# The order of SyncE's queue within a pair of heads: skewed stores ahead of the high transpose, skewed loads between the high and the low one

## The chip, the cores and the metric

The kernel runs on one core of a Trainium2 chip. The metric is the device time of one execution in microseconds. Three runs of the kernel before gave 1781.9, 1781.53 and 1777.4 us; their median is 1781.53 us.

## What is computed

The reference is one layer of a perceiver: cross attention of 64 queries per batch element (16 batch elements, 16 heads of 64) to a context of 1601 tokens, then self attention, then a mixture of 8 experts. The change lies in the cross attention alone. The first 77 context tokens are text, the next 16 an image, the last 1508 audio; each has its own softmax:

```python
q = _heads(x @ Wq)
k, v = _heads(ctx_t @ Wk), _heads(ctx_t @ Wv)
sim = jnp.einsum('bihd,bjhd->bhij', q, k) * SCALE
dist = jnp.clip(jnp.arange(TEXT)[None, :] - jnp.arange(nq)[:, None], -MAXREL, MAXREL) + MAXREL
sim = sim + jnp.einsum('bihd,ijd->bhij', q, rel_k[dist]) * SCALE
attn = jax.nn.softmax(sim, axis=-1)
out = jnp.einsum('bhij,bjhd->bihd', attn, v) + jnp.einsum('bhij,ijd->bihd', attn, rel_v[dist])
out = out + stream(Wk_ip, Wv_ip, ctx_i) * (jnp.tanh(alpha) + 1.0)
out = out + stream(Wk_ap, Wv_ap, ctx_a) * (jnp.tanh(beta) + 1.0)
out = out.reshape(b, nq, INNER) @ Wo + bo
```

The text needs a bias by relative position, clipped to 33 values. Moving between "by relative position" and "by key" shifts each query's row by one more place than the row above, which is what the word skewed means below.

## The kernel before

The program has six phases one after another; the cross attention (`cross_attention`) takes from about 195 to 1425 us. It loops over 16 batch elements ("batches", 0 to 15), and in each over 8 pairs of heads (`p`, 0 to 7); `r = 8 b + p` counts pairs through. All numbers are carried as a high and a low float16 part, and a product is three matmuls (`mm3`, lines 51 to 53).

**Audio.** For each pair PE computes scores `S` against the turned context, DVE takes the maximum, ACT the exponential (`prob`, line 1016) and its high part (`prob_h`, 1024), POOL the low part (`prob_l`, 797). SyncE (SP) then issues two DMA transposes, `turn_prob`: the high one when `psplit_hi` tells that ACT is done and `u_ready` that PE has finished with the buffer (line 715), the low one when `psplit_lo` tells that POOL is done (717). PE multiplies the result, `probT`, with the context (`prob_ctx`, writing `U_bank`). There are two buffers of `prob_h`, `prob_l` and `probT`; SP's pair `p` turns the probabilities of pair `r + 2`, which PE multiplies two pairs later. Within a pair PE goes: first third of `prob_ctx`, the fold for the next batch, the other two thirds, the text's step, then the scores of pair `r + 3`.

**Text and image** go once a batch, in two halves of 4 pairs, spread over the pairs:

- pairs 0 and 1: PE computes the text's scores of half 0 and 1, ACT copies them (1064), POOL widens the rows (`rel_ext`), SP stores them to memory (`store_scores`, line 682) and reads them back skewed (`load_scores`, two DMAs of line 691 into `rel_q`);
- pairs 2 and 3: POOL adds `rel_q` (`add_relative`, line 820); pairs 3 and 4: POOL subtracts the maximum (812, 813) and ACT takes the exponential of `tprob` (1078);
- pairs 4 and 5: POOL scales to weights (828, 829; `tp_ready`), SP stores them (`store_probs`, line 696) and reads them back skewed (`load_probs`, two DMAs of line 706 into `tprob`);
- pairs 6 and 7: PE, after `prob_ctx` of that pair, turns the weights of half 0 and 1 (`turn_text`, line 920), waiting for `pb_loaded`, the landing of the reads.

Every reading back waits on SP for the landing of its store (`ext_stored`, `p_stored`). The order on ACT is fixed too: at the end of pair 3 and 4 the text's exponential stands before the audio's exponential of the next pair, and PE's scores wait for that one, because `S` has one buffer.

**SP's queue** is one engine's program: an instruction that waits holds all behind it. Besides the above it issues the turning of the next batch's context (`turn_ctx`, two transposes of line 725 a piece), loads of the text's `V_b` (pair 1), `KT_b` and `q_diag` (pair 2) and, in pair 5, of the context two batches on (`ctx_nat`, line 448, 1408 KB). All of it goes through one hardware queue, q1.

Of the kernel before, what the change touches and what calls it, by code (L numbers as in the profile page):

```python
# [563 lines left out]
def cross_attention(nc, m, scr, OT, audio, rel, queries, context, ident):  # L564
# [57 lines left out]
    csplit_hi, csplit_lo = m.sem("csplit_hi"), m.sem("csplit_lo")  # L622
    ta_ready, tc_ready, td_ready = m.sem("text_scores_ready"), m.sem("tprob_turned"), m.sem("text_values_ready")
# [10 lines left out]
    REL1 = REL0 + NREL  # L634
    LAST = B * PAIRS
    SCORES_AT, MAX_AT, SUMS_AT, TURN_AT = (0, 1), (3, 4), (4, 5), (6, 7)
    HALVES = (slice(0, 768), slice(768, AUD))

    def rows_of(c):
# [5 lines left out]
    def batches(eng, body):  # L645
        for b in range(B):
            body(b, b % 2, min(2, B - 1 - b))


    def pieces_at(r):  # L650

        b, p = divmod(r, PAIRS)
        if b >= B - 1:
            return 1 - b % 2, b + 1, ()
        first = (0, 1) if b else ()
        return 1 - b % 2, b + 1, (first, (2,) if b else (0, 1, 2), (3,), (4,), (5,), (), (), ())[p]
# [3 lines left out]
    @block.sync  # L660
    def _(sp):
        def flat(t, offset, n):

            whole = t.rearrange(" ".join("abcd"[:len(t.shape)]) + " -> (" + " ".join("abcd"[:len(t.shape)]) + ")")
            return whole[bass.ds(offset, n)]

        def load_kt(at):
            sp.dma_start(KTb[:, :, :, :].rearrange("p s m j -> p (s m j)"),
                         flat(scr["kt"], at, P * KT_ROW).rearrange("(p f) -> p f", p=P)).then_inc(kt_loaded, 16)

        def load_v(text_at, image_at):
            v = Vb[:, :, :].rearrange("j s n -> j (s n)")
            sp.dma_start(v[0:TXT, :], flat(scr["v"], text_at, TXT * V_ROW).rearrange("(j f) -> j f", j=TXT)).then_inc(v_loaded, 16)
            sp.dma_start(v[TXT:TI, :], flat(scr["v"], image_at, IMG * V_ROW).rearrange("(j f) -> j f", j=IMG)).then_inc(v_loaded, 16)

        V_ROW, KT_ROW = 2 * INNER, 2 * PAIRS * TI
        V_IMG = B * TXT * V_ROW
        NAT0 = TI * D
        def store_scores(b, half):

            sp.wait_ge(ext_ready, 2 * (2 * b + half + 1))
            sp.dma_start(scr["skew_r"][b, half], ext[half][:, :, :].rearrange("q m x -> q (m x)")).then_inc(ext_stored, 16)

        def load_scores(b, half):

            sp.wait_ge(ext_stored, 16 * (2 * b + half + 1))
            rows = scr["skew_r"][b, half]
            for e in range(2):
                skewed = bass.AP(tensor=rows.tensor, offset=rows.offset + e * NQ * 4 * EXT + NQ - 1,
                                 ap=[[4 * EXT - 1, NQ], [EXT, 4], [1, TXT]])  # L690
                sp.dma_start(Rq[half][e * NQ:(e + 1) * NQ, :, :], skewed).then_inc(r_loaded[half], 16)

        def store_probs(b, half):

            sp.wait_ge(tp_ready, 2 * (2 * b + half + 1))
            sp.dma_start(scr["skew_p"][(b % 2) * 2 + half].rearrange("q (m x) -> q m x", m=4)[:, :, MAXREL:MAXREL + TXT],
                         tprob[half][:, :, 0:TXT]).then_inc(p_stored, 16)

        def load_probs(b, half):

            sp.wait_ge(p_stored, 16 * (2 * b + half + 1))
            rows = scr["skew_p"][(b % 2) * 2 + half]
            for e in range(2):
                skewed = bass.AP(tensor=rows.tensor, offset=rows.offset + e * NQ * 4 * PAD + 1,
                                 ap=[[4 * PAD + 1, NQ], [PAD, 4], [1, NREL - 2]])
                sp.dma_start(tprob[half][e * NQ:(e + 1) * NQ, :, TI + 1:KV - 1], skewed).then_inc(pb_loaded[half], 16)

        def turn_prob(r):

            if r == 0:  # L710
                sp.wait_ge(pad_zeroed, 4)
            if r >= 2:
                sp.wait_ge(u_ready, r - 1)
            sp.wait_ge(psplit_hi, 2 * (r + 1))
            sp.dma_start_transpose(PT[r % 2][0][:, :, :], prob_s[r % 2][0][:, :]).then_inc(pt_loaded[r % 2], 16)
            sp.wait_ge(psplit_lo, 2 * (r + 1))
            sp.dma_start_transpose(PT[r % 2][1][:, :, :], prob_s[r % 2][1][:, :]).then_inc(pt_loaded[r % 2], 16)

        def turn_ctx(b, j):

            if b == 0 and j == 0:
                sp.wait_ge(ctx_pad_zeroed, 4)
            sp.wait_ge(csplit_lo, b * NPREP + j + 1)
            for s in range(2):
                sp.dma_start_transpose(ctxT[b % 2][s][:, 2 * j:2 * j + 2, :, :].rearrange("d c k j -> d (c k) j"),
                                       ctx_s[b % 2][s][:, 2 * j:2 * j + 2, :].rearrange("j c d -> j (c d)")).then_inc(ctxt_loaded[j // 2], 16)

        for j in range(NPREP):
            turn_ctx(0, j)
        sp.dma_start(Vb[TI:KV, :, :].rearrange("j s n -> j (s n)"), scr["relv"]).then_inc(relv_loaded, 16)  # L730
        load_kt(0)
        load_v(0, V_IMG)
        sp.wait_ge(csplit_lo, NPREP)
        context.load(sp, NAT0 + CTX * D, NAT0 + (CTX + MAIN) * D)
        turn_prob(0)
        turn_prob(1)

        def body(b, parity, left):

            nat_at = (b * (CTX * D) + (NAT0 + 2 * CTX * D))  # L740
            nat_tail_at = (b * (CTX * D) + (NAT0 + 2 * CTX * D + MAIN * D))
            kt_at = (b * (P * KT_ROW) + P * KT_ROW)
            vt_at = b * (TXT * V_ROW)
            vi_at = b * (IMG * V_ROW) + V_IMG
            prepared = (b + 2) * NPREP
            for p in range(PAIRS):
                r = b * 8 + p
                if r + 2 < LAST:
                    turn_prob(r + 2)
                for j in pieces_at(r)[2]:  # L750
                    turn_ctx(b + 1, j)
                if p == 0:
                    store_scores(b, 0)
                elif p == 1:
                    load_scores(b, 0)
                    store_scores(b, 1)
                    if b:
                        sp.wait_ge(td_ready, 2 * b)
                        load_v(vt_at, vi_at)
                elif p == 2:  # L760
                    load_scores(b, 1)
                    if left:
                        sp.wait_ge(ta_ready, 2 * b + 2)
                        load_kt(kt_at)
                    if left > 1:
                        queries.load(sp, b + 2)
                elif p == 4:
                    store_probs(b, 0)
                elif p == 5:
                    load_probs(b, 0)  # L770
                    store_probs(b, 1)
                    if left > 1:
                        sp.wait_ge(csplit_lo, prepared)
                        context.load(sp, nat_at, nat_tail_at)
                elif p == 6:
                    load_probs(b, 1)

        batches(sp, body)

    @block.gpsimd  # L780
    def _(pool):
# [9 lines left out]
        def prob_lo(r):  # L791
            if r >= 2:
                pool.wait_ge(pt_loaded[r % 2], 32 * (r // 2))
            hi, lo = prob_s[r % 2]
            for n, c in enumerate(HALVES):
                pool.wait_ge(psplit_hi, 2 * r + n + 1)
# [214 lines left out]
    def _(act):  # L1011
# [7 lines left out]
        def prob_hi(r):  # L1019
            act.wait_ge(prob_ready, r + 1)  # L1020
            if r >= 2:
                act.wait_ge(pt_loaded[r % 2], 32 * (r // 2))
            for c in HALVES:
                act.activation(prob_s[r % 2][0][:, c], prob[:, c], ACT.Copy).then_inc(psplit_hi, 1)  # L1024
# [1108 lines left out]
```

## Time and profile before

| | |
|---|---|
| median of 3 runs | 1781.53 us |
| the profiled execution, its own time | 1786.75 us |
| its span, first to last instruction | 1784.9 us |
| mean granted TensorE clock over the span | 0.946 |
| PE busy | 1602.3 us, 90% of the span |
| DVE, ACT, POOL busy | 57%, 44%, 39% |
| queue q1 | 631143 packets, 63.2% of the 16 DMA engines' span |

Time is in microseconds from the first instruction. An engine's busy share is a mean over six phases. Of SP the profile shows the issue of each DMA, from the moment its waits have ended; how long the issue takes is not how long the transfer takes, which is told by "issue to landing". Matmul ends are modelled. A granted clock of 1.00 is 2.4 GHz, 0.50 is 1.2 GHz, and a value between them is a mean over time.

### The profile page before, as it was taken

How to read it: one execution, taken by the hardware profiler on the slowest of the kernel's cores; microseconds unless marked ns; L12 is line 12 of the kernel's file. 1: busy time of each engine (PE TensorE's matmuls, PEld its weight loads, DVE VectorE, ACT ScalarE, POOL GpSimd, SP SyncE). 2: the span in 40 equal slices, each digit the busy share in tenths (PEclk: the TensorE clock that was granted, in tenths of full speed). 3: DMA queues.
4: the chain of work that ended last, by engine and by line, in shares of the span. 5: the costliest groups of instructions: out<-in, count | busy, mean ns of one | idle time of the engine just before them, and what ended most of it. 6: DMA issues, size and time to landing. Idle time of an engine off the chain costs nothing. (4 is left out here: it accounts for less than half of the span.)

```text
span 1784.9 us, 32891 instructions
## 1 busy us (share of the span) xinstructions
PE 1602.3 (90%) x13085; PEld 1119.4 (63%) x13085; DVE 1020.3 (57%) x2370; ACT 777.5 (44%) x1322; POOL 687.3 (39%) x613
## 2 busy tenths in 40 slices
PE   0993899999999999999999999999999858889997
PEld 0652567677777777677676767777777644553544
DVE  2553355655655555565565556555554456855886
ACT  1842444444444444444444444444444322444432
POOL 0303353543535444353534445353444415410232
PEclk7995899999999999999999999999999978987999
DMA  4386697877879778798977889787886510020110
GB/s 125 147 249 171 146 177 125 169 147 146 163 141 182 139 146 152 141 164 151 180 131 145 158 146 166 142 177 130 154 158 119 86 45 13 2 72 18 54 36 24
DMA packets 631296, 229.23 MB, mean 128 GB/s; under 512 B 594617, under 2 KB 617349, under 8 KB 628839
## 3 DMA queue, kind: packets, MB, share of 16 engines
q1 hardware_dynamic: 631143, 227.12, 63.2%
q8 instruction: 104, 1.70, 0.4%
q14 instruction: 49, 0.40, 0.1%
HBM read 68.63 MB, written 32.58 MB: 57 GB/s over the span
## 5 line engine op out<-in xcount | busy, mean ns | idle before, releaser
L797 POOL TENSOR_TENSOR prob_l<-prob,prob_h 128x768 f16<-128x768 f32 (+1 forms) x256 | 408.6, 1618 | 663.0 <-ACT prob_h L1024 663.0
L51 PE MATMUL U_bank<-ctx_h,probT_h 128*128 128x256 f16 (+1 forms) x1536 | 420.0, 273 | 0.4 <-DMA probT_l<-prob_l 0.4
L53 PE MATMUL U_bank<-ctx_h,probT_l 128*128 128x256 f16 (+1 forms) x1536 | 419.5, 273 | 0.0
L52 PE MATMUL U_bank<-ctx_l,probT_h 128*128 128x256 f16 (+1 forms) x1536 | 419.4, 273 | 0.0
L1086 DVE TENSOR_REDUCE maxes<-S 128x1 f32<-128x512 f32 (+1 forms) x384 | 261.8, 682 | 217.7 <-PE S L53 217.4
L51 PE MATMUL S<-ctxT_h,q_fold_h 128*128 128x512 f16 (+2 forms) x1024 | 327.2, 329 | 23.2 <-ACT prob L1016 10.3
L52 PE MATMUL S<-ctxT_l,q_fold_h 128*128 128x512 f16 (+2 forms) x1024 | 336.2, 328 | 0.0
L1016 ACT ACTIVATE prob<-S,negmax 128x1508 f32<-128x1508 f32 x128 | 193.7, 1513 | 318.8 <-DVE negmax L1091 318.6
L53 PE MATMUL S<-ctxT_h,q_fold_l 128*128 128x512 f16 (+2 forms) x1024 | 316.3, 328 | 0.0
L1024 ACT ACTIVATE prob_h<-prob 128x768 f16<-128x768 f32 (+1 forms) x256 | 198.4, 829 | 0.2
L53 PEld LDWEIGHTS U_bank<-ctx_h,probT_l 128*128 128x128 f16 (+1 forms) x1536 | 150.2, 98 | 18.2
L51 PEld LDWEIGHTS U_bank<-ctx_h,probT_h 128*128 128x128 f16 (+1 forms) x1536 | 150.4, 98 | 15.6 <-DMA probT_l<-prob_l 0.6
L52 PEld LDWEIGHTS U_bank<-ctx_l,probT_h 128*128 128x128 f16 (+1 forms) x1536 | 150.6, 98 | 14.9
L53 PEld LDWEIGHTS S<-ctxT_h,q_fold_l 128*128 128x128 f16 x1024 | 101.1, 99 | 80.9 <-issue 6.3
L51 PEld LDWEIGHTS S<-ctxT_h,q_fold_h 128*128 128x128 f16 x1024 | 101.0, 99 | 80.4 <-issue 24.5
L52 PEld LDWEIGHTS S<-ctxT_l,q_fold_h 128*128 128x128 f16 x1024 | 101.2, 99 | 51.6 <-issue 3.4
L1102 DVE TENSOR_SCALAR u_sb<-U_bank,rden,gains 128x256 f32<-128x256 f32 x128 | 69.6, 544 | 97.6 <-PE U_bank L53 96.7
L58 ACT ACTIVATE uT_h<-M 128x256 f16<-128x256 f32 x128 | 49.0, 383 | 144.4 <-PE M L883 144.4
L63 DVE SCALAR_TENSOR_TENSOR q_fold_l<-M,q_fold_h 128x256 f16<-128x256 f32 x126 | 53.2, 424 | 100.0 <-ACT q_fold_h L58 99.8
L1753 POOL TENSOR_TENSOR acc<-acc,tb 128x1024 f32<-128x1024 f32 x16 | 37.7, 2354 | 157.0 <-DVE tb L2060 157.0
L1109 DVE SCALAR_TENSOR_TENSOR OT<-M,OT 64x64 f32<-64x64 f32 (+1 forms) x320 | 82.2, 257 | 17.0 <-PE M L53 14.8
L1078 ACT ACTIVATE tprob<-tprob 128x372 f32<-128x372 f32 x32 | 16.5, 517 | 138.3 <-POOL tprob L813 138.3
(353 smaller groups left out, 3063.8 us busy)
## 6 DMA issues: line engine op xcount, KB each, us to landing
ctx_nat<-in_ctx SPq DMA_DIRECT2D x16, 1408.0 KB
skew_score_scratch<-rel_ext SPq DMA_DIRECT2D x32, 280.0 KB, 2.7
expert_f<-in_w SPq DMA_DIRECT2D x24, 256.0 KB, 3.5
kt_scratch<-KT SPq DMA_DIRECT2D x4, 1488.0 KB, 11.7
KT_b<-kt_scratch SPq DMA_DIRECT2D x16, 372.0 KB, 3.8
v_scratch<-v_out SPq DMA_DIRECT2D x11, 512.0 KB, 4.6
V_b<-v_scratch SPq DMA_DIRECT2D x16, 308.0 KB
rel_q<-skew_score_scratch SPq DMA_DIRECT2D x64, 77.0 KB, 2.4
```

The source lines that it names most:

```text
L51: pe.matmul(out, lh, rh, start=first, stop=False)
L52: pe.matmul(out, lh, rl, start=False, stop=False)
L53: return pe.matmul(out, ll, rh, start=False, stop=last)
L58: return act.activation(hi, src, ACT.Copy, scale=scale)
L63: return dve.scalar_tensor_tensor(out=lo, in0=src, scalar=scale, in1=hi, op0=ALU.mult, op1=ALU.subtract)
L797: pool.tensor_tensor(lo[:, c], prob[:, c], hi[:, c], ALU.subtract).then_inc(psplit_lo, 1)
L1016: act.activation(prob[:, :], S[:, :, :].rearrange("p n f -> p (n f)")[:, 0:AUD], ACT.Exp, bias=negmax[:, 0:1], scale=1 / (SA * SA), accum_ ...
L1024: act.activation(prob_s[r % 2][0][:, c], prob[:, c], ACT.Copy).then_inc(psplit_hi, 1)
L1086: dve.tensor_reduce(maxes[:, n:n + 1], S[:, n, 0:width(n)], X, ALU.max).then_inc(maxes_ready, 1)
L1102: dve.tensor_scalar(u_sb[:, :], Ub[:, 0:D], rden[:, 0:1], gains[:, 1:2], ALU.mult, ALU.mult).then_inc(u_normed, 1)
L1109: ins = dve.scalar_tensor_tensor(out=dst, in0=src[h, :, h], scalar=scale, in1=dst, op0=ALU.mult, op1=ALU.add)
L1753: pool.tensor_tensor(at, at, tb[half][:, :, :], ALU.add).then_inc(acc_ready, 1)
```

## The change

Only SP's program is altered; the other engines' programs, the semaphores and the amounts moved are the same. `turn_prob` is cut into `turn_high` and `turn_low`. In each pair SP now issues: the skewed store, if the pair has one; the high transpose; the skewed read of that same half; the low transpose; the context's transposes; the ordinary loads. Stores and reads of the scores stand in pairs 1 and 2, those of the weights in pairs 5 and 6.

```diff
+    SKEW_SCORES_AT, SKEW_PROBS_AT = (1, 2), (5, 6)
...
-        def turn_prob(r):
+        def turn_high(r):
...
             sp.wait_ge(psplit_hi, 2 * (r + 1))
             sp.dma_start_transpose(PT[r % 2][0][:, :, :], prob_s[r % 2][0][:, :]).then_inc(pt_loaded[r % 2], 16)
+
+        def turn_low(r):
+
             sp.wait_ge(psplit_lo, 2 * (r + 1))
             sp.dma_start_transpose(PT[r % 2][1][:, :, :], prob_s[r % 2][1][:, :]).then_inc(pt_loaded[r % 2], 16)
...
+                if p in SKEW_SCORES_AT:
+                    store_scores(b, SKEW_SCORES_AT.index(p))
+                if p in SKEW_PROBS_AT:
+                    store_probs(b, SKEW_PROBS_AT.index(p))
                 if r + 2 < LAST:
-                    turn_prob(r + 2)
+                    turn_high(r + 2)
+                if p in SKEW_SCORES_AT:
+                    load_scores(b, SKEW_SCORES_AT.index(p))
+                if p in SKEW_PROBS_AT:
+                    load_probs(b, SKEW_PROBS_AT.index(p))
+                if r + 2 < LAST:
+                    turn_low(r + 2)
                 for j in pieces_at(r)[2]:
                     turn_ctx(b + 1, j)
-                if p == 0:
-                    store_scores(b, 0)
-                elif p == 1:
-                    load_scores(b, 0)
-                    store_scores(b, 1)
-                    if b:
-                        sp.wait_ge(td_ready, 2 * b)
-                        load_v(vt_at, vi_at)
-                elif p == 2:
-                    load_scores(b, 1)
...
-                elif p == 4:
-                    store_probs(b, 0)
-                elif p == 5:
-                    load_probs(b, 0)
-                    store_probs(b, 1)
...
-                elif p == 6:
-                    load_probs(b, 1)
+                if p == 1 and b:
+                    sp.wait_ge(td_ready, 2 * b)
+                    load_v(vt_at, vi_at)
...
+                if p == 5 and left > 1:
+                    sp.wait_ge(csplit_lo, prepared)
+                    context.load(sp, nat_at, nat_tail_at)
```

SP's queue in batch 1, from the reading of half 0's scores (`rel_q`) to that of half 1's, before; `probT` are the two transposes, `ctxT` the context's:

```order
L691 DMA rel_q<-skew_score_scratch 64x4x77 x2
L682 DMA skew_score_scratch<-rel_ext 128x560
L673 DMA V_b<-v_scratch 77x2048
L674 DMA V_b<-v_scratch 16x2048
L715 DMA_TRANSPOSE probT_h<-prob_h 128x12x128
L717 DMA_TRANSPOSE probT_l<-prob_l 128x12x128
L725 DMA_TRANSPOSE ctxT_h<-ctx_h 128x4x128
L725 DMA_TRANSPOSE ctxT_l<-ctx_l 128x4x128
L691 DMA rel_q<-skew_score_scratch 64x4x77 x2
```

The same stretch now:

```order
L692 DMA rel_q<-skew_score_scratch 64x4x77 x2
L721 DMA_TRANSPOSE probT_l<-prob_l 128x12x128
L729 DMA_TRANSPOSE ctxT_h<-ctx_h 128x4x128
L729 DMA_TRANSPOSE ctxT_l<-ctx_l 128x4x128
L674 DMA V_b<-v_scratch 77x2048
L675 DMA V_b<-v_scratch 16x2048
L683 DMA skew_score_scratch<-rel_ext 128x560
L716 DMA_TRANSPOSE probT_h<-prob_h 128x12x128
L692 DMA rel_q<-skew_score_scratch 64x4x77 x2
```

Each reading has moved ahead of a low transpose and two context transposes; between half 1's store and its reading stands one high transpose, where four transposes and two loads stood.

SP's queue in batch 1, from half 0's store of weights (`tprob`) at the turn from pair 4 to 5 to half 1's reading in pair 6, before:

```order
L696 DMA skew_prob_scratch<-tprob 512x1x77
L715 DMA_TRANSPOSE probT_h<-prob_h 128x12x128
L717 DMA_TRANSPOSE probT_l<-prob_l 128x12x128
L706 DMA tprob<-skew_prob_scratch 64x4x31 x2
L696 DMA skew_prob_scratch<-tprob 512x1x77
L448 DMA ctx_nat<-in_ctx 128x2816
L449 DMA ctx_nat<-in_ctx 100x256
L715 DMA_TRANSPOSE probT_h<-prob_h 128x12x128
L717 DMA_TRANSPOSE probT_l<-prob_l 128x12x128
L706 DMA tprob<-skew_prob_scratch 64x4x31 x2
```

And now:

```order
L697 DMA skew_prob_scratch<-tprob 512x1x77
L716 DMA_TRANSPOSE probT_h<-prob_h 128x12x128
L707 DMA tprob<-skew_prob_scratch 64x4x31 x2
L721 DMA_TRANSPOSE probT_l<-prob_l 128x12x128
L448 DMA ctx_nat<-in_ctx 128x2816
L449 DMA ctx_nat<-in_ctx 100x256
L697 DMA skew_prob_scratch<-tprob 512x1x77
L716 DMA_TRANSPOSE probT_h<-prob_h 128x12x128
L707 DMA tprob<-skew_prob_scratch 64x4x31 x2
L721 DMA_TRANSPOSE probT_l<-prob_l 128x12x128
```

Both readings have moved ahead of their pair's low transpose, and half 1's store has moved from ahead of the context load to behind it.

## Rows read from the trace of the kernel before

A window of a pair runs from PE's first `prob_ctx` matmul of that pair to the first of the next; a window of a batch from that of its pair 0. Batch 15, the last, is in no window.

**Rows 1.** Windows, batches 0-14: start:end, length, busy (instructions) by engine, PEclk, DMA share, GB/s

```profile
1285.73:1359.26 73.53, 73.53 (x676) 55.21 (x674) 44.11 (x115) 35.11 (x61) 34.71 (x32) 1.00 0.77 135
sum 1160.68, PE 1119.37 PEld 833.62 DVE 666.67 ACT 542.36 POOL 523.59; mean PE 74.62 PEld 55.57 DVE 44.44 ACT 36.16 POOL 34.91
```

**Rows 2.** Waits of PE in the attention stage: us in total, times, longest

```profile
PE M L920 <- issue: 32.6, 21, 2.8
PE S L51 <- ACT prob L1016: 7.5, 7, 2.9
...
PE U_bank L51 <- DMA probT_l<-prob_l: 0.4, 1, 0.4
```

**Rows 3.** Windows of pairs 4 and 5 together, batches 0 to 13

```profile
623.49:640.80 17.31, 17.31 (x153) 12.91 (x151) 11.94 (x35) 8.33 (x14) 10.59 (x12) 1.00 0.90 151
...
sum 260.12, PE 249.56 PEld 178.53 DVE 175.01 ACT 115.18 POOL 163.07; mean PE 17.83 PEld 12.75 DVE 12.50 ACT 8.23 POOL 11.65
```

**Rows 4.** Windows of pair 6, batches 0 to 13

```profile
sum 136.57, PE 129.65 PEld 95.91 DVE 78.01 ACT 60.22 POOL 72.08; mean PE 9.26 PEld 6.85 DVE 5.57 ACT 4.30 POOL 5.15
```

**Rows 5.** Windows of pair 7, batches 0 to 13

```profile
650.59:664.22 13.63, 11.62 (x94) 8.30 (x92) 5.60 (x14) 5.34 (x9) 3.19 (x2) 0.87 0.68 135
...
sum 174.50, PE 150.67 PEld 111.15 DVE 78.69 ACT 74.73 POOL 44.60; mean PE 10.76 PEld 7.94 DVE 5.62 ACT 5.34 POOL 3.19
```

**Rows 6.** Timelines, batch 6, pairs 3-4: start, us, engine line, [idle before <-releaser]

```profile
701.97 0.78 POOL L820 TENSOR_TENSOR tprob<-tprob,rel_q 128x308 f32<-128x308 f32 x1 [2.28 <-DMA rel_q<-skew_score_scratch]
...
704.06 0.52 ACT L1078 ACTIVATE tprob<-tprob 128x372 f32<-128x372 f32 x1 [4.62 <-POOL tprob L813]
...
706.22 0.38 PE L51 MATMUL S<-ctxT_h,q_fold_h 128*128 128x512 f16 x1 [0.67 <-ACT prob L1016]
```

**Rows 7.** Timeline of SP's queue, batch 6, pair 2

```profile
690.25 2.23 SPq L715 DMA_TRANSPOSE probT_h<-prob_h  x1
...
697.98 2.06 SPq L691 DMA_DIRECT2D rel_q<-skew_score_scratch  x2
```

**Rows 8.** Timeline of SP's queue, batch 5, pairs 5 and 6

```profile
637.49 0.60 SPq L696 DMA_DIRECT2D skew_prob_scratch<-tprob  x1
638.19 2.65 SPq L715 DMA_TRANSPOSE probT_h<-prob_h  x1
640.88 1.44 SPq L717 DMA_TRANSPOSE probT_l<-prob_l  x1
642.36 1.62 SPq L706 DMA_DIRECT2D tprob<-skew_prob_scratch  x2
644.03 0.61 SPq L696 DMA_DIRECT2D skew_prob_scratch<-tprob  x1
644.68 0.63 SPq L448 DMA_DIRECT2D ctx_nat<-in_ctx  x1
...
645.84 3.70 SPq L715 DMA_TRANSPOSE probT_h<-prob_h  x1
649.59 3.29 SPq L717 DMA_TRANSPOSE probT_l<-prob_l  x1
652.92 1.26 SPq L706 DMA_DIRECT2D tprob<-skew_prob_scratch  x2
```

**Rows 9.** Timeline of PE, batch 5, pair 7: the turn of the second half

```profile
657.03 0.63 PE L920 MATMUL M<-ident,tprob 128*126 128x128 f32 x4 [2.02 <-issue]
```

**Rows 10.** Line L696 (stores of the weights), from issue to landing

```profile
DMA to landing us min/median/max: 2.5/2.9/4.3
```

**Rows 11.** Issue at 645.84 of L715 alone, to landing

```profile
DMA to landing us min/median/max: 7.7/7.7/7.7
```

**Rows 12.** DMA issues by line: count, KB each, median us to landing

```profile
probT_h<-prob_h SPq DMA_TRANSPOSE x128, 4.1
...
tprob<-skew_prob_scratch SPq DMA_DIRECT2D x64, 31.0 KB, 2.6
```

**Rows 13.** Waits of SP's queue over the whole span

```profile
SPq L714 <- ACT prob_h L1024: 169.6, 43, 10.0
```

More of the change, by code:

```diff
@@ L734, in _ @@
         context.load(sp, NAT0 + CTX * D, NAT0 + (CTX + MAIN) * D)
-        turn_prob(0)
-        turn_prob(1)
+        for r in range(2):
+            turn_high(r)
+            turn_low(r)
         def body(b, parity, left):
@@ L747, in body @@
                 r = b * 8 + p
+                if p in SKEW_SCORES_AT:
+                    store_scores(b, SKEW_SCORES_AT.index(p))
+                if p in SKEW_PROBS_AT:
+                    store_probs(b, SKEW_PROBS_AT.index(p))
                 if r + 2 < LAST:
-                    turn_prob(r + 2)
+                    turn_high(r + 2)
[5 more added lines that the diff above has]
+                    turn_low(r + 2)
                 for j in pieces_at(r)[2]:
                     turn_ctx(b + 1, j)
-                if p == 0:
-                    store_scores(b, 0)
-                elif p == 1:
-                    load_scores(b, 0)
-                    store_scores(b, 1)
-                    if b:
-                        sp.wait_ge(td_ready, 2 * b)
-                        load_v(vt_at, vi_at)
-                elif p == 2:
-                    load_scores(b, 1)
[L762 to L766, printed above, removed]
-                elif p == 4:
-                    store_probs(b, 0)
-                elif p == 5:
-                    load_probs(b, 0)
-                    store_probs(b, 1)
-                    if left > 1:
-                        sp.wait_ge(csplit_lo, prepared)
-                        context.load(sp, nat_at, nat_tail_at)
-                elif p == 6:
-                    load_probs(b, 1)
+                if p == 1 and b:
+                    sp.wait_ge(td_ready, 2 * b)
+                    load_v(vt_at, vi_at)
+                if p == 2 and left:
+                    sp.wait_ge(ta_ready, 2 * b + 2)
+                    load_kt(kt_at)
+                if p == 2 and left > 1:
+                    queries.load(sp, b + 2)
+                if p == 5 and left > 1:
+                    sp.wait_ge(csplit_lo, prepared)
+                    context.load(sp, nat_at, nat_tail_at)
         batches(sp, body)
```

## The prediction

> **What bounds the kernel now.** First I cut the cross attention into batches and read the windows [rows 1]. Batch 14, which loads no context for a later batch, takes 73.53 us, and PE is busy in all of it. The fifteen windows sum to 1160.68 us, so batches 0 to 13 take 1087.2 us, 57.7 us more than fourteen times 73.53. PE sets the pace, and what can be won lies in the stretches where it stands still. Cut by pair, pairs 0 to 3 hold nothing (they are not shown). Pairs 4 and 5 together take 17.31 us where PE never stops (batch 5) and 260.12 us over fourteen batches: 260.12 - 14 x 17.31 = 17.8 us too much [rows 3]. Pair 6: 136.57 - 129.65 busy = 6.9 us [rows 4]. Pair 7: in batch 5 PE is busy for 11.62 us at a mean granted clock of 0.87; the 0.13 that is missing of 13.63 us is 1.8 us of work at 1.2 instead of 2.4 GHz, so the work itself is 9.85 us. 174.50 - 14 x 9.85 = 36.6 us too much [rows 5]. Together 61.3 us, near the 57.7 of the batches; I take the parts.
>
> Next, who is waited for. PE's longest total is 32.6 us in 21 waits at line 920, the turning of the text's weights [rows 2]. The view names "issue" there; but in batch 5 the turn starts at 657.03, after 2.02 us of standing still, and the second of the two skewed reads, issued about 0.65 us after 652.92, lands 2.6 us later by the median, at 656.2, and in this trace behind two transposes [rows 8, 9, 12]. I take the landing as the releaser. Pairs 4 and 5 have another chain [rows 6]: POOL waits 2.28 us at line 820 until the scores' skewed read of half 1 lands, ACT waits 4.62 us for POOL before the text's exponential at 704.06, and PE's scores wait 0.67 us at 706.22 for the audio's exponential that ACT could only start after it. So both chains begin at a skewed read that SP issued late.
>
> **Scores, halves 0 and 1 (pairs 1 and 2).** In batch 6 the high transpose of pair 2 went out at 690.25 and took 2.23 us to issue; the read followed at 697.98 [rows 7]. Half 1's store will stand just ahead of that high transpose, at about 689.6 (0.65 us before it). Its landing I take from the stores of the weights, 2.9 us, at most 4.3 [rows 10]: 692.5 to 693.9. The read then goes out 4.1 to 5.5 us earlier than before. POOL's wait was 2.28 us, so it would be gone with 2 us to spare. Half 0's read moves up too, but nobody waits for it. The 17.8 us come back: **-17.8**.
>
> The price: SP is now held between the high and the low transpose until the store has landed. The high one's issue ends at 692.48, so the hold is 0 to 1.4 us; twice a batch, at most 2.8. All that SP issues next, the context's transposes, `KT_b`, `q_diag` and the transposes of pair 3, goes later by that. What hides it: PE waited for a low transpose only once in the stage, 0.4 us [rows 2], so there is some slack, though pair 5 comes sooner than before; and transposes issued into a fuller queue take longer to issue (3.29 us against 1.44, [rows 8]), so part of a hold is given back. Ends: 0 and 14 x 2.8 = 39 us. I take 0.25 us a batch, near the lower end because of that single 0.4: **+3.5**.
>
> **Weights, half 0 (pair 5).** Store and high transpose stay. In batch 5 the read went out at 642.36; it can go once the high one is out (640.84) and the store, issued at 637.49, has landed: 640.4 by the median, 641.8 at the worst [rows 8, 10]. That is 0.6 to 1.5 us earlier, and pair 6 lost 6.9 / 14 = 0.5 us on average. **-6**; ends -6.9 and -3.
>
> **Weights, half 1 (pair 6).** Here the store goes from ahead of the context load to behind it. In batch 5, with half 0's read at 640.85 to 641.8, its 1.62 us of issue and 1.44 for the low transpose, the context load goes out at 643.9 to 644.9 (before: 644.68), and the store about 1.1 us later, at 645.0 to 646.0. The high transpose issued just behind the context load took 7.7 us to land instead of the median 4.1 [rows 11, 12], so the load costs what follows it some 3.6 us; the store lands at 645.0 + 2.9 + 3.6 = 651.5 to 652.5. The read is then issued, hardly sooner than 652.92 [rows 8]; but only the high transpose is ahead of it, the low one no longer. Taking 0.65 us to its second part and 2.6 to land, PE could turn at 654.8 to 655.9 instead of 657.03. It was ready at 657.03 - 2.02 = 655.0. So 0 to 0.9 us of the 2.02 stay here; if the landing takes what it took behind two transposes (657.03 - 652.92 = 4.1), up to 1.6. I take 0.8 us a batch, and the lower clock in two batches instead of the seven that show it now: 14 x 0.8 + 2 x 1.8 = 14.8 stay of 36.6: **-22**. Ends: -36.6 and 0.
>
> **Everything else at nothing.** The low transposes of pairs 5 and 6 go out later by the read and the hold. They feed PE two pairs on, about 17 us by [rows 3], against a landing of 4.1. The ordinary loads are wanted pairs or a batch later. SP has room over a batch: it waited 169.6 us for ACT's `prob_h` [rows 13].
>
> **Sum.** -17.8 + 3.5 - 6 - 22 = -42.3. The profiled execution took 1786.75 us itself: 1744.4. It lies 5.2 us above the median of the three runs. Whether that is the waits that go or something that stays no row tells, so I carry over about half: **1742 us**.
>
> **Rival A: the context load holds the store fully.** In [rows 11] the transpose behind the load is late by 3.6 us; if the store, and SP behind it, are late by some 2 us more than I took, pair 7 gains nothing: -17.8 + 3.5 - 6 = -20.3, 1766 from the profiled execution, 1764 with the same half. For it: the issue at 645.84 itself took 3.70 us, so the queue is truly full there. Against: the read no longer has the low transpose ahead of it. The Trainium skill, page "DMA: Bandwidth & Descriptors", section "Queues, rings and completion order", says that on each DMA engine descriptors are consumed in ring order; the 7.7 us agree. By that rule alone, with the whole of the load ahead of the store, the sum would be this rival's 1764.
>
> **Rival B: gains and losses cancel.** The same, with the read landing 0.7 us later than before and the lower clock in all fourteen batches: 14 x 0.7 + 7 x 1.8 = 22.4 us lost against 20.3 won, 1784 us by the median. This is also about what comes out if line 920 waits for something else than the landing and SP's lag moves elsewhere.
>
> **Rival C: slower, through the holds.** SP is one queue, and four times a batch a low transpose now stands behind a round trip to memory. If holds at pairs 1 and 2 come near 1.4 us each and no slack is left before PE's pair 5, PE stops there: 14 x 2.8 = 39 us, with the lower clock in half of those stops 7 x 1.8 = 13 us more, and pair 7 gains nothing: +52 - 17.8 - 6 = +28, 1809 us by the median. It decides from a total hold beyond slack of (17.8 + 6) / 14 = 1.7 us a batch. Against it: only one wait for a low transpose in 128. The Trainium skill, page "Perfetto Trace Analysis", section "DMA Instruction — HWDGE (DVE, Sync)", says that a DMA's semaphore is raised only after its write is confirmed, with a surprisingly long delay when the target is HBM. The trace agrees in kind: 0.60 us to issue, 2.9 to land, 4.3 at most.
>
> **Chances and range.** Forecast 0.65, A 0.20, B 0.07, C 0.08. About 0.3%, 5.3 us, is what a measurement of this kernel can tell from no change. Forecast and A are faster by more: 0.85; B is the same: 0.07; C slower: 0.08. The low end is all 61.3 us returned without a price, and the median's whole 5.2 us: 1786.75 - 61.3 - 5.2 = 1720. The high end takes in A's 1764 with 4 us more for holds: 1768. B and C, 0.15, lie outside.
>
> **What would show it.** Right: PE's waits at line 920 fall from 32.6 us to some 12; POOL's waits for `rel_q` vanish and pairs 4 and 5 take 17.3 to 17.6 us; pair 7 averages about 10.9; the skewed reads are issued right behind the high transpose or up to 1.4 us after it, in pair 6 later; SP shows waits for the landings of the stores. Wrong: new waits of PE for `probT_l` in pair 5 (C); pair 7 still near 12.5 us, with half 1's read issued later than 7.7 us after pair 6 began on PE's side (A, B).

## The result: 1761.19 us against 1781.72 us, and the profile after

Four runs of each kernel gave medians of 1761.19 us (1757.84 to 1766.17) after and 1781.72 us (1777.4 to 1782.28) before; the ratio is 0.9892, 95% interval [0.9862, 0.9922]. The kernel became faster by 1.1%, half of the 2.2% forecast. The profiled execution took 1763.04 us, span 1761.2 us, against 1786.75 and 1784.9 us: 23.7 us less, where the sum had said 42.3.

Cut into the same windows as before, batches 0 to 14 first, then pairs 4 and 5, pair 6 and pair 7 of batches 0 to 13 (of pairs 4 and 5 and of pair 7 also batch 6):

```profile
sum 1136.14, PE 1104.56 PEld 832.00 DVE 657.67 ACT 544.28 POOL 520.76; mean PE 73.64 PEld 55.47 DVE 43.84 ACT 36.29 POOL 34.72
...
688.38:707.90 19.52, 17.66 (x152) 12.97 (x149) 11.94 (x35) 8.34 (x14) 12.10 (x13) 1.00 0.86 162
sum 259.91, PE 246.12 PEld 181.68 DVE 167.13 ACT 116.72 POOL 157.92; mean PE 17.58 PEld 12.98 DVE 11.94 ACT 8.34 POOL 11.28
...
sum 128.39, PE 127.98 PEld 96.86 DVE 77.08 ACT 60.27 POOL 56.73; mean PE 9.14 PEld 6.92 DVE 5.51 ACT 4.31 POOL 4.05
...
716.99:729.30 12.31, 10.00 (x94) 7.42 (x92) 5.61 (x14) 5.34 (x9) 3.19 (x2) 1.00 1.08 163
sum 158.83, PE 141.46 PEld 104.83 DVE 78.53 ACT 74.77 POOL 44.69; mean PE 10.10 PEld 7.49 DVE 5.61 ACT 5.34 POOL 3.19
```

These answer to [rows 1], [rows 3], [rows 4] and [rows 5]. Beside the terms of the sum:

| batches 0 to 13, us | before | after | measured | predicted |
|---|---|---|---|---|
| pairs 4 and 5 (scores -17.8, holds +3.5) | 260.12 | 259.91 | -0.2 | -14.3 |
| pair 6 (weights, half 0) | 136.57 | 128.39 | -8.2 | -6 |
| pair 7 (weights, half 1) | 174.50 | 158.83 | -15.7 | -22 |
| all else (the rest of the 23.7) | | | +0.4 | 0 |

So two terms failed, and by far the larger miss is in pairs 4 and 5, where nothing was won. PE's waits in the attention stage, in the columns of [rows 2], say what took the place of the old wait:

```profile
PE M L921 <- issue: 17.8, 14, 2.3
PE S L51 <- DMA ctxT_l<-ctx_l: 9.9, 8, 2.1
PE U_bank L51 <- DMA probT_l<-prob_l: 3.9, 6, 0.9
...
PE S L51 <- ACT prob L1017: 2.9, 1, 2.9
```

The old chain is gone: of the waits for ACT's `prob` one is left, at the start of the stage, and at line 821 POOL adds `rel_q` without standing still (in batch 6 at 686.88, straight after its previous instruction; before, it waited 2.28 us there [rows 6]). Gone with it is a second row of the view of before, short waits of PE's scores in pair 5:

```profile
PE S L51 <- issue: 5.3, 8, 0.7
```

In its place stand two waits that [rows 2] shows hardly or not at all, 13.8 us together: PE's scores wait for the last piece of the turned context, `ctxT_l`, and `prob_ctx` waits for `probT_l`. Line 921 (920 before) kept 17.8 of 32.6 us.

SP's queue in batch 6, from half 1's scores to half 1's weights (the stretch of [rows 7], and what [rows 8] shows of batch 5):

```profile
677.81 0.41 SPq L683 DMA_DIRECT2D skew_score_scratch<-rel_ext  x1
678.32 2.32 SPq L716 DMA_TRANSPOSE probT_h<-prob_h  x1
681.55 1.25 SPq L692 DMA_DIRECT2D rel_q<-skew_score_scratch  x2
682.85 1.62 SPq L721 DMA_TRANSPOSE probT_l<-prob_l  x1
...
688.52 0.58 SPq L669 DMA_DIRECT2D KT_b<-kt_scratch  x1
689.14 1.20 SPq L483 DMA_DIRECT2D q_diag_h<-q_scratch  x2
690.38 1.31 SPq L483 DMA_DIRECT2D q_diag_l<-q_scratch  x2
691.79 1.50 SPq L716 DMA_TRANSPOSE probT_h<-prob_h  x1
...
704.12 1.27 SPq L729 DMA_TRANSPOSE ctxT_l<-ctx_l  x1
705.43 0.60 SPq L697 DMA_DIRECT2D skew_prob_scratch<-tprob  x1
...
711.02 0.91 SPq L448 DMA_DIRECT2D ctx_nat<-in_ctx  x1
711.98 0.38 SPq L449 DMA_DIRECT2D ctx_nat<-in_ctx  x1
712.40 0.56 SPq L697 DMA_DIRECT2D skew_prob_scratch<-tprob  x1
713.06 5.71 SPq L716 DMA_TRANSPOSE probT_h<-prob_h  x1
719.56 2.24 SPq L707 DMA_DIRECT2D tprob<-skew_prob_scratch  x2
```

Three things are to be seen. The read of the scores goes out at 681.55, 0.91 us after the high transpose's issue has ended: the hold. The last context piece goes out at 704.12, and PE's scores start 2.53 us later. And behind the context load the high transpose keeps SP busy until 718.77 and half 1's store of the weights holds it until it has landed; the read goes out at 719.56. The two places on PE:

```profile
706.65 0.34 PE L51 MATMUL S<-ctxT_h,q_fold_h 128*128 128x384 f16 x1 [1.49 <-DMA ctxT_l<-ctx_l]
...
723.73 0.63 PE L921 MATMUL M<-ident,tprob 128*126 128x128 f32 x4 [2.31 <-issue]
```

From issue to landing, of the three issues at 704.12, 712.40 and 713.06:

```profile
DMA to landing us min/median/max: 2.5/2.5/2.5
...
DMA to landing us min/median/max: 7.1/7.1/7.1
...
DMA to landing us min/median/max: 10.0/10.0/10.0
```

704.12 + 2.5 = 706.6 is when PE goes on. The store takes 7.1 us where [rows 10] had 2.9 by the median, and the high transpose behind it 10.0 where [rows 11] had 7.7 for the one behind the context load. SP's own waits for the stores, of which the view of [rows 13] has a single one, of 1.9 us at line 706:

```profile
SPq L692 <- DMA skew_score_scratch<-rel_ext: 26.4, 28, 2.0
...
SPq L707 <- DMA skew_prob_scratch<-tprob: 20.9, 28, 1.9
```

Twelve runs follow. Each ratio is to the kernel before, run on the same chip, with its 95% interval; the windows are those of the table, of one profile each. Where PE never stops, pairs 4 and 5 take 14 x 17.31 = 242.3 us [rows 3], and what is above that is called the excess of pairs 4 and 5: 17.8 us before, 17.6 after.

### The profile page after: what moved, and what is told of

Same layout as the page of the kernel before. It is cut to its first block and busy times, and to the rows that moved or that the text cites. A ratio compares the mean times of both kernels' runs of the same rounds, so it can differ in the third digit from the quotient of the medians.

```text
span 1761.2 us, 32891 instructions
## 1 busy us (share of the span) xinstructions
PE 1591.8 (90%) x13085; PEld 1119.1 (64%) x13085; DVE 1011.5 (57%) x2370; ACT 779.7 (44%) x1322; POOL 684.6 (39%) x613
## 5 line engine op out<-in xcount | busy, mean ns | idle before, releaser
L63 DVE SCALAR_TENSOR_TENSOR ctx_l<-ctx_nat,ctx_h 128x512 f16<-128x512 f32 (+2 forms) x112 | 64.9, 606 | 9.2 <-ACT ctx_h L58 9.2
```

The costliest lines, as they stand in the source:

```text
L63: return dve.scalar_tensor_tensor(out=lo, in0=src, scalar=scale, in1=hi, op0=ALU.mult, op1=ALU.subtract)
```

## Experiments on the two halves of the change

**The scores' part alone** (the weights' stores and reads go back to where they stood before):

```diff
-                if p in SKEW_PROBS_AT:
-                    store_probs(b, SKEW_PROBS_AT.index(p))
...
-                if p in SKEW_PROBS_AT:
-                    load_probs(b, SKEW_PROBS_AT.index(p))
...
+                if p == 4:
+                    store_probs(b, 0)
+                if p == 5:
+                    load_probs(b, 0)
+                    store_probs(b, 1)
```

> The scores' part of the change alone (pairs 1 and 2); the weights' stores and reads in pairs 4 to 6 as before. Theory 1 (holds give in pairs 4 and 5 what the earlier read took away there): pairs 4 and 5 at 255 to 262 us over batches 0 to 13, pair 6 at 130 to 137 and pair 7 at 168 to 178 as before, the ratio to the kernel before 0.995 to 1.003. Rival, the earlier reads of the scores are part of what pair 7 gained: pair 7 under 166 and the ratio under 0.993.

Measured: 0.9998 [0.9982, 1.0014]; pairs 4 and 5 254.3, pair 6 140.8, pair 7 170.5 us. Alone it is worth nothing: by the windows pairs 4 and 5 win 5.8 us and pair 7 4.0, pair 6 gives back 4.2, and of the 5.6 us that are left the ratio shows none.

**The weights' part alone**, run on two chips:

```diff
-                if p in SKEW_SCORES_AT:
-                    store_scores(b, SKEW_SCORES_AT.index(p))
...
+                if p == 0:
+                    store_scores(b, 0)
+                if p == 1:
+                    load_scores(b, 0)
+                    store_scores(b, 1)
...
+                if p == 2:
+                    load_scores(b, 1)
```

> The weights' part of the change alone (pairs 5 and 6); the scores' stores and reads in pairs 0 to 2 as before. Theory 1: pairs 4 and 5 at 256 to 262 us with the old chain (POOL waiting for the scores' read), pair 6 at 128 to 131, pair 7 at 155 to 163, the ratio 0.986 to 0.992: nearly all of the change's gain. Rival (gains come only with both): the ratio over 0.993, pair 7 over 166.

> The weights' half of the change alone, beside the whole change on one chip. If the scores' half costs more than it brings: ratio to the kernel before 0.981 to 0.985, and below that of the whole change by 0.003 to 0.008. If it is worth nothing either way: both within 0.002 of each other.

**The changed kernel once more**, on the second of these chips:

> The changed kernel itself, beside its weights' half alone on one chip: ratio to the kernel before 0.986 to 0.992, pairs 4 and 5 near 260 us, pair 7 near 159. If its first profile was an odd one: pairs 4 and 5 below 255.

Measured: the weights alone 0.9824 [0.9789, 0.9860] and 0.9816 [0.9793, 0.9840], the whole change beside the second of these 0.9864 [0.9829, 0.9899]. Pairs 4 and 5 take 259.1 and 260.9 us with the weights alone, on the old wait (ACT's `prob` 7.4 and 7.8 us), pair 7 152.4 and 156.2. The whole change shows 255.0 and 157.7 us in this second profile, neither near 260 nor below 255, so one profile's excess scatters by some 5 us (17.6 and 12.7 for the same kernel), and pair 7's sum by 1 to 4. The weights' part alone is at least as fast as the whole; that the scores' part costs something is likely but not shown, since on the same chip the intervals just overlap.

## Experiments on pairs 4 and 5

Two theories. **Holds:** SP's waits for the scores' stores (26.4 us) push its later transposes past PE's need. **Issue:** SP has no time to spare in pairs 2 to 5 because of what it must issue there, so that any lag shows; the loads of `KT_b` and `q_diag` in pair 2 are part of it.

**No hold** (the scores' reads go behind the low transpose, as their stores then land beside it):

```diff
-                if p in SKEW_SCORES_AT:
-                    load_scores(b, SKEW_SCORES_AT.index(p))
...
                     turn_low(r + 2)
+                if p in SKEW_SCORES_AT:
+                    load_scores(b, SKEW_SCORES_AT.index(p))
```

> As the changed kernel, but the reads of the scores (pairs 1 and 2) stand behind the low transpose and ahead of the context's transposes, so that SP has nothing to hold it there; the weights as changed. Theory 1, the holds (26.4 us at line 692) make the context's last piece and pair 3's transposes late for PE: pairs 4 and 5 fall from 259.9 to 244 to 251 us over batches 0 to 13, the waits for ctxT_l and probT_l from 13.8 to under 5, the kernel to 1747 to 1755. Rival, SP's issue work alone is too long for a PE that no longer waits and the holds only fill time lost anyway: pairs 4 and 5 stay at 256 to 262, the kernel at 1757 to 1764. Pairs 6 and 7 stay by both.

Measured: 0.9824 [0.9797, 0.9851]; pairs 4 and 5 251.2 us, pair 7 162.5. PE's waits in the stage:

```profile
PE S L51 <- DMA ctxT_l<-ctx_l: 5.6, 5, 2.1
...
PE U_bank L51 <- DMA probT_l<-prob_l: 0.6, 1, 0.6
```

13.8 us of waits became 6.2, the excess 8.9. So the holds are a part of it, between 3.8 and 8.7 us by the two profiles of the changed kernel, but not all. The lower of these is no more than the scatter; but the scores' part alone and two kernels below, which keep the holds and the loads in pair 2, show an excess of 12.0, 14.6 and 19.0 us, so that 8.9 lies below all five. The read lands 1.1 us later here against PE, and of the old chain one wait for `prob` of 0.4 us is back.

**The loads of `KT_b` and `q_diag` in pair 6** instead of pair 2:

```diff
-                if p == 2 and left:
+                if p == 6 and left:
...
-                if p == 2 and left > 1:
+                if p == 6 and left > 1:
                     queries.load(sp, b + 2)
```

> As the changed kernel, but the loads of KT_b and q_diag, five issues of about 3.2 us in all, go out in pair 6 behind the rest instead of pair 2. By the theory of holds and by that of SP's issue work alike, pairs 4 and 5 fall from 259.9 to 242 to 246 us and the waits for ctxT_l and probT_l vanish: the kernel at 1744 to 1750. If those waits come from the splitting of the context on ACT and DVE, and not from SP, they stay: pairs 4 and 5 at 256 to 262, the kernel at 1758 to 1764. Pair 7 stays at 155 to 160; it rises only if the five loads get ahead of half 1's read, which they don't.

Measured: 0.9667 [0.9629, 0.9705]. Windows of pairs 4 and 5, and of pair 7:

```profile
681.96:699.28 17.32, 17.32 (x152) 12.94 (x150) 11.94 (x35) 8.33 (x14) 10.25 (x11) 1.00 0.95 155
sum 242.32, PE 242.32 PEld 181.02 DVE 166.45 ACT 116.10 POOL 143.89; mean PE 17.31 PEld 12.93 DVE 11.89 ACT 8.29 POOL 10.28
...
sum 145.24, PE 139.58 PEld 104.23 DVE 78.53 ACT 74.73 POOL 44.68; mean PE 9.97 PEld 7.45 DVE 5.61 ACT 5.34 POOL 3.19
```

PE does not stop once in pairs 4 and 5: the excess is 0.0, with the holds still there:

```profile
SPq L692 <- DMA skew_score_scratch<-rel_ext: 27.6, 28, 2.3
```

SP's queue in batch 6, pairs 2 and 3, and the last context piece:

```profile
679.95 2.10 SPq L729 DMA_TRANSPOSE ctxT_l<-ctx_l  x1
682.15 1.46 SPq L716 DMA_TRANSPOSE probT_h<-prob_h  x1
...
693.61 1.27 SPq L729 DMA_TRANSPOSE ctxT_l<-ctx_l  x1
```

Behind the context piece of pair 2 the next transpose follows at once, where the changed kernel issued loads for 691.79 - 688.52 = 3.3 us. The last context piece moves by about as much. Averaged over batches 1 to 13, by the trace's landing times, it lands this long after PE's `prob_ctx` of pair 5 ends:

| kernel | before | changed | no hold | loads in pair 6 |
|---|---|---|---|---|
| last `ctxT_l` lands, us | 2.55 | 3.53 | 2.92 | 0.39 |

Of the 3.1 us between changed and loads in pair 6, 2.9 are in its issue (0.70 us after that end against 2.18 before it), and only 0.2 in the time from issue to landing (2.82 and 2.57 us): it is SP's time that was short; the transfers themselves took hardly less. PE's scores come to that piece about 3.0 us after the same end (in batch 6 of this run 2.99 us, without a wait). The kernel before met this with half a microsecond to spare, and the change missed it by half a microsecond on average, in eight batches by enough to show. Pair 7 was expected to stay at 155 to 160 us and fell to 145.2: a miss. SP reaches pair 6 earlier too, so that half 1's read lands 9.40 us after `prob_ctx` of pair 6 ends instead of 10.13, and PE waits at line 921 for 5.4 us in all instead of 17.8.

**The same move in the kernel before:**

> The kernel before with nothing changed but KT_b and q_diag loaded in pair 6, behind half 1's read, instead of pair 2. Theory 1 says that SP's lag behind PE from pair 2 on is the common cause: in the kernel before it delays nothing ahead of the scores' read, so POOL's chain stays in part: pairs 4 and 5 at 246 to 258, pair 7 at 150 to 168, the ratio 0.975 to 0.990. If the skewed order is what matters and the loads only fill time: pairs 4 and 5 at 258 to 262, ratio over 0.993. If the lag is everything and the skewed order nothing: ratio under 0.970, as in the changed kernel with these loads moved (0.9667).

Measured: 1.0016 [0.9990, 1.0041]; pairs 4 and 5 263.3 us, with 8.2 us of waits for ACT's `prob`. A miss, and a telling one. There the chain from the scores' late read is still in force, although the last context piece now lands 0.89 us after the end of `prob_ctx` of pair 5 instead of 2.55. Either cure alone gives nothing (0.9998 and 1.0016 above); together, in a kernel that has the weights' part as well, they give back all the 17.8 us.

## Experiments on pair 7

Two theories for what stays at line 921. **Store:** half 1's store has moved behind the context load, lands 7.1 us late and holds SP. **Read:** the read itself only has to be behind the load.

**Half 1's store ahead of the context load**, at the end of pair 5, the read where it is:

```diff
-                if p in SKEW_PROBS_AT:
-                    store_probs(b, SKEW_PROBS_AT.index(p))
+                if p == 5:
+                    store_probs(b, 0)
...
+                if p == 5:
+                    store_probs(b, 1)
                 if p == 5 and left > 1:
```

> As the changed kernel, but half 1's store of the weights stands ahead of the context load again (end of pair 5), its read stays between pair 6's high and low transpose. Theory 1, the store lands late because it stands behind the 1408 KB load (7.0 us from issue to landing in the changed kernel, 3.15 before): SP is held no longer, the read goes out right behind the high transpose, pair 7's windows of batches 0 to 13 fall from 158.8 to 140 to 146 us, the kernel to 1744 to 1750 us. Rival, the high transpose itself is stuck behind the load and the read behind it wherever the store stands: pair 7 stays at 155 to 160, the kernel at 1758 to 1764. Pairs 4 and 5 stay at 260 by both.

Measured: 0.9853 [0.9823, 0.9882]; pair 7 161.4 us, not better than the 158.8 and 157.7 of the changed kernel. SP's queue in batch 6:

```profile
709.68 0.87 SPq L697 DMA_DIRECT2D skew_prob_scratch<-tprob  x1
710.60 0.64 SPq L448 DMA_DIRECT2D ctx_nat<-in_ctx  x1
711.28 0.38 SPq L449 DMA_DIRECT2D ctx_nat<-in_ctx  x1
711.76 4.08 SPq L716 DMA_TRANSPOSE probT_h<-prob_h  x1
715.88 2.06 SPq L707 DMA_DIRECT2D tprob<-skew_prob_scratch  x2
```

From issue to landing, the store at 709.68, the transpose at 711.76 and the two reads from 715.88:

```profile
DMA to landing us min/median/max: 3.5/3.5/3.5
...
DMA to landing us min/median/max: 10.4/10.4/10.4
...
DMA to landing us min/median/max: 6.1/6.3/6.5
```

The store lands in half the time, and nothing holds SP before the read any more: over batches 1 to 13 the read is issued 4.8 us after the end of `prob_ctx` of pair 6, instead of 7.0. But it lands 10.40 us after it, instead of 10.13. So the theory I had put first fell: freeing SP from the store gains nothing. One thing else changed with it: with the store ahead the context load goes out 0.23 us before that end, 1.2 us later than the 1.44 in the changed kernel. In both kernels the read lands shortly behind the high transpose ahead of it (at 10.40 behind 9.54, at 10.13 behind 8.78).

**The context load behind the read**, in pair 6:

```diff
-                if p == 5 and left > 1:
+                if p == 6 and left > 1:
                     sp.wait_ge(csplit_lo, prepared)
```

> As the changed kernel, but the context load goes out in pair 6, behind the low transpose, instead of pair 5. Theory 1 (the load ahead of store, high transpose and read makes half 1's read late): the store lands in 2.9 us, the read right after the high transpose, pair 7 falls from 158.8 to 138 to 141 us, the kernel to 1742 to 1748. Rival: the context comes some 8 us later, ACT waits for it at the end of pair 7, and what pair 7 gains is lost in pairs 0 and 1 of the next batch (131.7 and 123.0 us over 13 batches before): the kernel at 1755 to 1770. Pairs 4 and 5 stay at 260 by both, unless the queue is fuller in pair 7 and 0.

Measured: 0.9720 [0.9687, 0.9753]. Window of pair 7 in batch 6, the sum, and SP's queue in that batch:

```profile
710.74:720.55 9.81, 9.81 (x94) 7.49 (x92) 5.61 (x14) 5.45 (x9) 3.20 (x2) 1.00 1.12 257
sum 137.40, PE 137.40 PEld 104.91 DVE 78.55 ACT 75.87 POOL 44.80; mean PE 9.81 PEld 7.49 DVE 5.61 ACT 5.42 POOL 3.20
```

```profile
704.85 0.90 SPq L697 DMA_DIRECT2D skew_prob_scratch<-tprob  x1
706.33 1.45 SPq L716 DMA_TRANSPOSE probT_h<-prob_h  x1
708.06 1.28 SPq L707 DMA_DIRECT2D tprob<-skew_prob_scratch  x2
709.38 2.58 SPq L721 DMA_TRANSPOSE probT_l<-prob_l  x1
712.00 0.58 SPq L448 DMA_DIRECT2D ctx_nat<-in_ctx  x1
```

PE never stops in pair 7. The whole of 174.50 - 137.40 = 37.1 us was there to be had, and the 21.4 of it that the change left come back when the context load no longer stands ahead of the read. Moving `KT_b` and `q_diag` alone brought 13.6 of them, so the load and SP's lag work together here. Here the high transpose takes 1.45 us to issue, not 5.71, and the read lands 5.56 us after the end of `prob_ctx`. Pairs 4 and 5 stay at 261.3 us: the context load has no part in what PE loses there.

## Experiments that put the cures together

`KT_b`, `q_diag` and the context all in pair 6, behind half 1's read, in three kernels: the changed one, the changed one without the hold in pairs 1 and 2, and the one before.

```diff
-                if p == 2 and left:
+                if p == 6 and left > 1:
+                    sp.wait_ge(csplit_lo, prepared)
+                    context.load(sp, nat_at, nat_tail_at)
+                if p == 6 and left:
...
-                if p == 5 and left > 1:
```

> The changed kernel with the context load, KT_b and q_diag all in pair 6 behind the low transpose. If the two waits are separate, SP's lag (pairs 4 and 5) and the load ahead of half 1's read (pair 7), their gains add: pairs 4 and 5 at 242 to 244, pair 7 at 137 to 139, the ratio 0.960 to 0.964. Rival: the context load with five more behind it makes SP late in pair 7 and pair 0 of the next batch, and PE waits there for probT_l or ctxT_l: the ratio 0.966 or more, with pair 0 or 1 over 142 or 133.

> The changed kernel with the scores' skewed reads moved behind the low transpose (no hold in pairs 1 and 2) and the context load, KT_b and q_diag in pair 6. If holds and SP's issue work are the same lag, and it is gone once the loads are in pair 6: pairs 4 and 5 242 to 244 us, pair 7 137 to 140, ratio 0.963 to 0.969, as with the loads in pair 6 alone. If the holds still cost where the lag is gone: pairs 4 and 5 below 242 and a ratio 0.002 to 0.005 lower than that kernel's.

> The kernel before, with the context load, KT_b and q_diag moved into pair 6 behind half 1's skewed read (nothing else of the order changed). If the context load ahead of the read is pair 7's cause in the kernel before as it was in the changed one: pair 7 falls from 174.5 to 138 to 150 us over batches 0 to 13, pairs 4 and 5 stay near 262 (the chain through the scores' late read stays), pair 6 near 136; ratio to the kernel before 0.978 to 0.987. If the skewed order is needed for it (half 1's read with the transposes of pair 6 ahead of it comes too late anyway): pair 7 165 to 172, ratio 0.995 to 1.000.

| kernel, loads in pair 6 | ratio | pairs 4+5 | pair 6 | pair 7 |
|---|---|---|---|---|
| changed | 0.9678 [0.9645, 0.9711] | 242.3 | 127.3 | 137.4 |
| changed, no hold | 0.9638 [0.9614, 0.9662] | 244.1 | 127.3 | 137.4 |
| before | 0.9817 [0.9789, 0.9845] | 262.1 | 137.3 | 137.4 |

With the loads in pair 6 the order of the change is worth 262.1 - 242.3 + 137.3 - 127.3 = 29.8 us; with the loads where they were, 24.1 by the table of the result. And moving the loads in the kernel before brings as much (0.9817) as the change does (0.9864 on the same chip). The first kernel was expected at 0.960 to 0.964 and came out no faster than with only `KT_b` and `q_diag` moved (0.9667): pair 7 gains 7.9 us more, and 2 us are lost in pair 0, where PE's list now has waits for `q_diag_l`, 1.0 us in all; the rest is within the intervals. The hold shows no cost once SP has time: without it pairs 4 and 5 take 1.8 us more, not less, with the read landing 1.2 us later and two short waits of the old chain back. The three kernels at 0.964 to 0.968 beat the kernel before and the change; they cannot be told apart.

## Why the prediction failed, and what in it was right

The measured 1761.19 us lie inside the range, but not through the mechanism that was forecast: the range reached up to 1768 to take in Rival A, whose reason is not what the trace shows either. That the time fell into it is luck.

**Right: both chains begin at a late skewed read.** POOL waits for `rel_q` no more. The read of the scores goes out 4.2 us earlier against PE (24.85 instead of 29.08 us after `prob_ctx` of pair 0 ends), within the forecast 4.1 to 5.5, and lands 4.0 us earlier (28.43 instead of 32.40). That the term of -17.8 is real is shown by the loads' move: 242.3 us.

**Failed: "Ends: 0 and 14 x 2.8 = 39 us. I take 0.25 us a batch", +3.5.** The price was 17.6 us in the first profile (12.7 in the second), inside the ends I had named, and it took back all that the scores' term gave. The step that failed is "What hides it: PE waited for a low transpose only once in the stage". I asked whether PE had waited for SP's work, and of `probT_l` alone. I did not ask by how much that work had been in time. The context's transposes, which SP issues next after each low one, I named among what goes later, but not when PE needs them. The trace of before had the answer: the last piece landed 2.55 us after the end of `prob_ctx` of pair 5, against a need at about 3.0. PE comes there earlier by 17.8 / 14 = 1.3 us a batch once the old wait is gone, which is more than was to spare: without the holds too, 6.2 us of the new waits stay. "SP has room over a batch" failed with it: by the trace of before, 123 of the 169.6 us of [rows 13] fall into pair 0, and 8 into pairs 2 to 4. The hold's upper bound was too low as well. By SP's waits at line 692 it lasts 0.9 us on average and up to 2.0, where I had 1.4 at most: the scores' stores take 3.7 us to land by the median where they now stand, against 2.7 where they stood before, and the 2.9 that I used was that of the weights' stores.

**Right: weights, half 0.** -8.2 against -6, past the -6.9 that I had named as all there was in pair 6. PE's busy time of before was not the floor: where PE never stops, pair 6 takes 127.3 us (the table above), so 9.3 were there.

**Right in kind, too large: weights, half 1, -22.** Measured: -15.7; line 921 kept 17.8 us of waits where some 12 were forecast. The lower clock did go as forecast: stretches below 1.00 in the stage fell from nine to three, in pair 7 from seven to one, and the other batches of pair 7 that still wait show 10.00 us of busy PE, against 11.62 in [rows 5]. The term that was mis-sized is the stay, "I take 0.8 us a batch": 21.4 / 14 = 1.5 us stay, near the 1.6 that I had named as the most. I had reckoned with the store as what is late behind the load and the read as free after it. Moving the store shows that the read was late whichever of the two waited. The store's own landing was forecast at the right size (6.5 us, measured 7.0 by the mean of batches 1 to 13). One sum there is off: the later of the two times at which PE could turn is 655.8, not 655.9, and nothing hangs on it.

**Rival A** gave 1764 us, nearest to the 1761.19 measured, but for another reason: it had pairs 4 and 5 win and pair 7 not, and the trace shows the reverse. Of the read the runs show in batch 6: issued ahead of the context load it takes 2.3 to 3.7 us to land; issued 5.3 us after the load, with the store ahead, 6.1 to 6.5; issued 8.5 us after it, in the changed kernel, 3.4 to 3.7. The Trainium skill, page "DMA: Bandwidth & Descriptors", section "Queues, rings and completion order", says that descriptors are consumed in ring order on each DMA engine. The first two times agree with that; in the third case the load was 8.5 us old. **Rival C** had the mechanism that ate the gain, at the wrong price: SP's lag beyond PE's slack in pair 5. I had priced it at 3.5 us in the forecast and at 39 or more here, and gave it 0.08; the trace lay between.

## What to carry to other kernels

Before counting a removed wait as won, find what the waiting engine will meet next, and by how much each of those arrivals was early: one that never shows in the list of waits may be in time by half a microsecond. In these runs what was issued close behind the 1408 KB load was late (the high transpose landed after 7.7 to 10.4 us instead of 3.7), whether SP waited for a store or not; so put what is wanted soonest ahead of such a load, and what is wanted last in the stretch where the queue has time, read stretch by stretch and not over a whole loop. Two causes that bound the same place can look worthless when cured one by one.

## What the runs showed of the hardware that was not expected

The context load's own issue takes under a microsecond (0.91 us), and what blocks SP is the next transpose: 5.71 us to issue and 10.0 to land in the changed kernel, 4.08 and 10.4 with the store ahead, against 1.45 and 3.7 with no load ahead of it:

```profile
DMA to landing us min/median/max: 3.7/3.7/3.7
```

(the issue at 706.33 of the kernel with the context in pair 6). And a read issued 2.2 us earlier behind the same load landed 0.3 us later: that load had gone out 1.2 us later, and the read landed 10.6 us after it, where it was 11.6 in the changed kernel.
